# More places for the residual in the tail, its output pairs dealt anew, and the last two tiles one by one

## The diff under test

The tail's `xr` places grow from five to eight; the three new ones lie over `q1` and `ckv4`, which the scores read last. The first four tail loads are issued before the store of pair 10 in place of after the store of the last attention pair, three more once all scores are done, and later loads run six pairs ahead in place of three. The pairs in the tail are dealt to its units anew (3, 3, 3, 3, 4, 2 become 3, 4, 4, 4, 2). The last pair, (15, 1), is cut into its two tiles, each with its own projection, Silu, multiplication, addition and store; tile 30 goes behind unit 62, and tile 31 alone stands behind unit 63.

```
--- before.py
+++ after.py
@@ -79,9 +79,13 @@
         assert f_step[n] > max(unit_end.get(4 * n + 2, 0), m_step[2 * n + 1]) + 1
 
     tail = [(UT, 16, NKI, [("d", 3, 0)])]
-    for i, fs in ((1, ((0, 1), (1, 1), (2, 1))), (2, ((3, 1), (4, 1), (5, 1))), (3, ((6, 1), (7, 1), (8, 1))),
-                  (4, ((9, 1), (10, 1), (11, 1))), (5, ((12, 1), (13, 1), (14, 0), (14, 1))), (6, ((15, 0), (15, 1)))):
+    for i, fs in ((1, ((0, 1), (1, 1), (2, 1))), (2, ((3, 1), (4, 1), (5, 1), (14, 0))),
+                  (3, ((6, 1), (7, 1), (8, 1), (9, 1))), (4, ((10, 1), (11, 1), (12, 1), (13, 1))), (5, ((14, 1), (15, 0)))):
         tail.append((UT + i, 0, NKI, [("f", n, c) for n, c in fs]))
+
+    LAST = ("f", 15, 1)
+    tail[-1][3].append(("h", 0, 1))
+    tail.append((UT + 6, 0, NKI, [("h", 1, 1)]))
 
     order = []
     for u in range(STEPS):
@@ -89,13 +93,13 @@
     for blk in tail:
         order += blk[3]
     pair = {e: i for i, e in enumerate(order)}
-    finals = [e for e in order if e[0] == "f"]
+    finals = [e for e in order if e[0] == "f"] + [LAST]
     fin_no = {e: i for i, e in enumerate(finals)}
     NB = sum(e[0] == "f" for u in range(STEPS) for e in extra_at[u])
 
     def xbuf(i):
 
-        return (i % 2, i // 2) if i < NB else (2 + (i - NB) % 5, (i - NB) // 5)
+        return (i % 2, i // 2) if i < NB else (2 + (i - NB) % 8, (i - NB) // 8)
 
 
     done_order = [("o", unit, 0) for unit in (0, 1, 2, 3, 4, 6, 5, 7, 8)]
@@ -138,6 +142,10 @@
         sbuf = lambda name, shape, dt: sbw(es, name, shape, dt)
         xb = sbuf("xb", [128, KT * T], BF16)
         bwr = sbuf("bwr", [128, 2 * NKI * 128], BF16)
+
+        es_k = ExitStack()
+        xr_k = [sbw(es_k, "xr%d" % i, [128, 2 * CH], F32) for i in range(7, 10)]
+        es_k.close()
         q1 = sbuf("q1", [128, 8 * CH], BF16)
         ckv4 = sbuf("ckv4", [128, 2 * T], BF16)
         kaug = sbuf("kaug", [128, 16 * 56], BF16)
@@ -193,7 +201,7 @@
         es_tail = ExitStack()
         xr += [sbw(es_tail, "xr%d" % i, [128, 2 * CH], F32) for i in range(2, 6)]
         tbuf2 = sbw(es_tail, "tbuf2", [128, 2 * CH], F32)
-        xr += [sbw(es_tail, "xr6", [128, 2 * CH], F32)]
+        xr += [sbw(es_tail, "xr6", [128, 2 * CH], F32)] + xr_k
         es_tail.close()
         es2 = ExitStack()
         wor = sbw(es2, "wor", [128, 2 * 16 * 256], BF16)
@@ -216,8 +224,8 @@
         d_bp = [[sem("d_b%dp%d" % (mo, i)) for i in range(4)] for mo in range(4)]
         d_bw = [sem("d_bw0"), sem("d_bw1")]
         d_wo = [sem("d_wo0"), sem("d_wo1")]
-        d_xr = [sem("d_xr%d" % i) for i in range(7)]
-        d_out = [sem("d_out%d" % i) for i in range(7)]
+        d_xr = [sem("d_xr%d" % i) for i in range(10)]
+        d_out = [sem("d_out%d" % i) for i in range(10)]
 
         p_cs, p_bc, p_tr, p_rs, p_raw = sem("p_cs"), sem("p_bc"), sem("p_tr"), sem("p_rs"), [sem("p_raw0"), sem("p_raw1")]
         p_st, p_sto, p_q, p_gx, p_ka = sem("p_st"), sem("p_sto"), sem("p_q"), sem("p_gx"), sem("p_ka")
@@ -405,6 +413,8 @@
                 t.wait_ge(v_m, n + 1)
             elif kind == "d":
                 t.wait_ge(v_dc, n + 1)
+            elif kind == "h":
+                t.wait_ge(v_u, 2 * fin_no[LAST] + n + 1)
             else:
                 t.wait_ge(v_u, 2 * fin_no[order[i - 3]] + 2)
 
@@ -451,6 +461,15 @@
                 pair_free(t, e)
                 t.matmul(pair_bank(e, 0), sel2[:, :], tbuf[:, 0:CH], start=True, stop=True,
                          skip_group_check=True).then_inc(p_d, 1)
+            elif kind == "h":
+
+                t.wait_ge(v_m, KT)
+                pair_free(t, e)
+                for hf in range(2):
+                    mm = t.matmul(pair_bank(e, 0), mbuf[:, hf * D + (30 + n) * 128:hf * D + (31 + n) * 128],
+                                  abuf[:, hf * T + c * CH:hf * T + (c + 1) * CH],
+                                  start=(hf == 0), stop=(hf == 1), skip_group_check=True)
+                mm.then_inc(p_f, 1)
             else:
 
                 t.wait_ge(v_a, 2 * c + 2)
@@ -787,6 +806,11 @@
                 for e in extras:
                     if e[0] == "f":
                         tanh(e)
+                    elif e[0] == "h":
+                        i, b = fin_no[LAST], e[1]
+                        s.wait_ge(v_f, 2 * (30 + b) + 2)
+                        s.wait_ge(v_o, tb_last(i) + 1)
+                        s.activation(tb(i)[:, b * CH:(b + 1) * CH], fslot(30 + b, 1), AF.Silu).then_inc(a_th, 1)
 
 
         def centre(v, c, kt):
@@ -856,6 +880,18 @@
                 c_, hf = divmod(n, 2)
                 v.tensor_tensor(abuf[:, hf * T + c_ * CH:hf * T + (c_ + 1) * CH], tbuf[:, 0:CH], tbuf[:, CH:2 * CH],
                                 ALU.mult).then_inc(v_a, 1)
+            elif kind == "h":
+
+                i = fin_no[LAST]
+                w = tb(i)[:, n * CH:(n + 1) * CH]
+                v.wait_ge(a_th, i + n + 1)
+                v.wait_ge(p_f, i + n + 1)
+                v.scalar_tensor_tensor(w, src, boh[:, 30 + n:31 + n], w, ALU.add, ALU.mult).then_inc(v_u, 1)
+                v.wait_ge(v_u, 2 * i + n + 1)
+                k, used = xbuf(i)
+                v.wait_ge(d_xr[k], 16 * (used + 1))
+                x = xr[k][:, n * CH:(n + 1) * CH]
+                v.scalar_tensor_tensor(x, w, 2.0, x, ALU.mult, ALU.add).then_inc(v_o, 1)
             else:
 
                 i = fin_no[e]
@@ -1053,22 +1089,35 @@
             res_load(0)
             res_load(1)
             for i in range(NB):
+                if i == NB - 4:
+
+                    sy.wait_ge(p_m, KT)
+                    for j in range(NB, NB + 4):
+                        res_load(j)
+                if i == NB - 1:
+
+                    sy.wait_ge(p_sc, 2 * STEPS)
+                    for j in range(NB + 5, NB + 8):
+                        res_load(j)
                 out_store(i)
                 if i + 2 < NB:
                     res_load(i + 2)
 
-            sy.wait_ge(p_m, KT)
-            for i in range(NB, NB + 4):
-                res_load(i)
-
             sy.wait_ge(p_av, STEPS)
             res_load(NB + 4)
-            for i in range(NB, len(finals)):
+            for i in range(NB, len(finals) - 1):
                 out_store(i)
-                if i >= NB + 2 and i + 3 < len(finals):
-                    res_load(i + 3)
-            for k in range(7):
-                sy.wait_ge(d_out[k], 16 * (1 + max(xbuf(i)[1] for i in range(len(finals)) if xbuf(i)[0] == k)))
+                if i >= NB + 2 and i + 6 < len(finals):
+                    res_load(i + 6)
+
+            i = len(finals) - 1
+            k, _ = xbuf(i)
+            for b in range(2):
+                sy.wait_ge(v_o, i + b + 1)
+                sy.dma_start(out=dout.ap()[30 + b][:, tok(1)], in_=xr[k][:, b * CH:(b + 1) * CH]).then_inc(d_out[k], 16)
+            for j in range(10):
+                n = max(xbuf(i)[1] for i in range(len(finals)) if xbuf(i)[0] == j) + 1 + (j == k)
+                sy.wait_ge(d_out[j], 16 * n)
 
         with nc.Block() as block:
             block.gpsimd(prog_gpsimd)
```

## The program it belongs to

```
xn = layernorm(x)                          # (4, 2048, 4096), no scale or shift
q  = ((xn @ Wq_d + bq_d) @ W_qk + b_qk)    # 32 heads, 4 wide, through 12 latents
kv = xn @ Wkv_d + bkv_d                    # 4 latents, shared by the heads
s  = softmax(q @ kv.T / 2) @ (kv @ Wv_u + bv_u) @ Wo + bo
g  = silu(xn @ base_W.T + lora_out)        # 28 experts of rank 8, top 2 of the gate
out = x + s * g
```

## Where the time went without the edit

| | |
|---|---|
| measured, median of 3 runs (range) | 855.39 us (853.29 to 855.93) |
| the profiled execution: its time, and its span | 853.32 us, 851.8 us |
| PE / ACT / VectorE (DVE) busy over the span | 93% / 71% / 31% |
| granted TensorE clock, mean of each core | 0.986 to 0.994 |
| chain that ended last, by engine | PE 74%, DMA 12%, issue 5%, ACT 4%, DVE 4% |
| tail loads, xr<-xT_own from 764 us: count, median to landing | 18, 8.3 us |
| tail stores, outT<-xr from 764 us: count, median to landing | 19, 6.6 us |

### One profiled run, no edit

One profiled execution on the slowest core, in us unless ns is written; L12 is line 12 of the kernel. 1 busy time (PEld: TensorE's weight loads), 2 busy tenths in 40 slices (PEclk: granted clock), 3 DMA queues, 4 the chain that ended last, 5 costly groups with the idle time before them and its releaser, 6 DMA issues.

```text
span 851.8 us, 15556 instructions; the slowest of 8 cores (843.4 to 851.8 us)
## 1 busy us (share of the span) xinstructions
PE 792.5 (93%) x5584; PEld 294.9 (35%) x5584; DVE 260.1 (31%) x362; ACT 606.1 (71%) x628; POOL 81.4 (10%) x157
## 2 busy tenths in 40 slices
PE   1988999999999999999999999999999999999894
PEld 0333443333333333333333333333333333334342
DVE  1000359943311112111001323231422222236687
ACT  2444366478888897888988778888878888892231
POOL 4236113000000000000000000000000000000000
PEclk9999999999999999999999999999999999999998
DMA  8999999880787777677888868995432354537898
GB/s 122 160 165 163 163 164 162 149 139 15 139 152 131 125 132 130 125 138 135 150 151 158 154 138 156 179 187 141 127 78 40 77 139 92 114 78 191 222 317 289
DMA packets 40041, 123.26 MB, mean 145 GB/s; under 512 B 4096, under 2 KB 5504, under 8 KB 32288
## 3 DMA queue, kind: packets, MB, share of 16 engines
q0 software_dynamic: 21840, 88.55, 62.3%
q1 hardware_dynamic: 18128, 33.71, 12.2%
HBM read 194.01 MB, written 16.78 MB: 247 GB/s over the span
## 4 chain that ended last, share of the span: by engine, by line
PE 74%; DMA 12%; issue 5%; ACT 4%; DVE 4%; POOL 0%; DVEq 0%; ACTq 0%; SPq 0%; POOLq 0%
PE arena L369 48%; PE arena L479 9%; PE arena L496 8%; DMA xb<-xT_own 5%; ACT pbuf L784 4%; DMA xr<-xT_own 4%; DMA bw<-bwl 3%; PE arena L461 2%; PE arena L444 2%; DVE xb L796 1%; PE arena L506 1%; PE arena L514 1%; DMA outT<-xr 1%; DVE tbuf L870 1%; DVE xr L878 1%
## 5 line engine op out<-in xcount | busy, mean ns | idle before, releaser
L784 ACT ACTIVATE pbuf<-arena 128x1024 bf16<-128x1024 f32 x512 | 490.7, 1024 | 97.0 <-PE arena L479 92.2
L369 PE MATMUL arena<-xb,bwr 128*128 128x512 bf16 x1920 | 473.9, 382 | 10.3 <-DVE fb L801 8.0
L369 PEld LDWEIGHTS arena<-xb,bwr 128*128 128x128 bf16 x1920 | 168.7, 98 | 261.8 <-issue 98.0
L801 DVE TENSOR_TENSOR fb<-arena,rstd 128x512 f16<-128x512 f32 x50 | 34.5, 691 | 273.8 <-PE arena L369 273.8
L479 PE MATMUL arena<-q,ckv 6*128 6x512 bf16 x1024 | 110.3, 384 | 4.4 <-ACT pbuf L784 4.0
L496 PE MATMUL arena<-pbuf,kaug 128*32 128x512 bf16 x1024 | 78.8, 384 | 0.0
L479 PEld LDWEIGHTS arena<-q,ckv 6*128 6x128 bf16 x1024 | 29.8, 91 | 118.6 <-issue 117.0
L699 ACT ACTIVATE xsq<-xb 128x1024 bf16<-128x1024 bf16 x32 | 33.7, 1056 | 41.1 <-DMA xb<-xT_own 38.5
L304 POOL DMA_DIRECT2D bwr<-bwl x28 | 14.8, 530 | 427.6 <-PE arena L369 416.9
L870 DVE SCALAR_TENSOR_TENSOR tbuf<-arena,boh,tbuf 128x512 f32<-128x512 f32 x64 | 45.0, 744 | 18.0 <-PE arena L461 18.0
L727 ACT ACTIVATE xsq<-xst 128x1024 bf16<-128x1024 bf16 x32 | 32.6, 1051 | 20.8 <-PE arena L507 11.5
(11 more groups left out here) (139 smaller groups left out, 426.6 us busy)
## 6 DMA issues: line engine op xcount, KB each, us to landing
wor<-wol POOLq DMA_DIRECT2D x32, 1024.0 KB, 14.1
bwr<-bwl POOLq DMA_DIRECT2D x28, 1088.0 KB, 10.8
xr<-xT_own SPq DMA_DIRECT2D x32, 512.0 KB, 7.7
outT<-xr SPq DMA_DIRECT2D x32, 512.0 KB, 6.5
xb<-xT_own POOLq DMA_DIRECT2D x32, 256.0 KB, 18.0
xst<-xT_oth POOLq DMA_DIRECT2D x32, 256.0 KB, 22.6
xst<-la POOLq DMA_DIRECT2D x4, 504.0 KB, 19.9
bwr<-bwl POOLq DMA_DIRECT2D x6, 256.0 KB, 22.9
```

The lines of the kernel that those rows point to most:

```text
L369: return t.matmul(bank(k), w, x, start=(ki == 0), stop=(ki == NKI - 1), skip_group_check=True)
L784: s.activation(pslot(u, half), bank(p, 2), AF.Exp).then_inc(a_exp, 1)
L801: v.tensor_tensor(fslot(mo, c), bank(k), rstd[:, tok(c)], ALU.mult).then_inc(v_f, 1)
```

## On the chip

Faster: a run takes 0.65% less time than it did.

The kernel after took 849.59 us (median of 10 runs) against 854.52 us for the kernel before beside it; the ratio is 0.9935, with a 95% interval of 0.992 to 0.9949. That is 5.5 us less (4.4 to 6.8). Forecast were 847.5 us from 855.39, 7.9 us less. In some executions one die shows a lower clock and the time is some per cent longer (901.29 us with 0.90 to 0.93 on four cores); the ratios, the traces and the means over cores here are of undisturbed executions.

What follows compares the result with a forecast made beforehand. The prediction took the tail from about 764 us to be bound by VectorE's waits for late residual loads on a saturated DMA. 7.3 + 3.3 - about 2.7 gave 8 us less: 847.5 us, range 843.5 to 853.

Steps and rivals of the forecast that it cites:

- The wait that ends last in the tail is VectorE's wait for a residual load: Tail, from about 764 us: VectorE stood waiting for a residual load issued at 797.11 that took 14.06 us.
- Moving four loads (2.1 MB at 282 GB/s, 7.4 us) out of the busy stretch: Tail: four loads of 0.52 MB go into the attention, taking 7.4 us of transfers out of the saturated stretch.
- TensorE gains 7.3 us when the waits go: Tail after unit 59: TensorE alone would reach the last scaling at 835.2 in place of 842.50 us, 7.3 us earlier.
- The end behind the last scaling shortens by 3.3 us: After the last scaling: one half tile remains, about 6 us in place of 9.3; 3.3 us in the sum.
- About 2.7 us is lost to VectorE's pace and to stores that queue: Tail: VectorE's 11.5 us against TensorE's 10.9, and stores queueing on a busy DMA, take about 2.7 us off the gain.
- 8 us less in all: Whole kernel: the gains in the tail less the losses make 8 us less, 847.5 us; chance of faster 0.85.
- The strongest way to the other side: Attention and tail: early loads hold up weight loads and SyncE's queue, stores pile up, 859 us; chance of slower 0.05.

## Afterwards

### Why the direction was right and the size too large

The main cause of the gain: with eight places each residual load in the tail is asked for six pairs ahead of its use in place of three, and that removes VectorE's waits for loads. With the places and their loads alone the kernel took 847.6 us, ratio 0.9911 (0.9878 to 0.9944): VectorE's waits fell from 9.9 us (mean of the eight cores) to zero, and the stretch from the tail's opening to the last scaling of a unit from 65.5 to 59.2 us. With the new dealing and the cut last pair alone it took 855.35 us, ratio 1.0013 (0.9996 to 1.003). The whole change, ratio 0.9935 (0.992 to 0.9949), can't be told from the places and loads alone.

VectorE turns out a pair every 2.7 us (two multiplications of 0.74 and an addition of 1.23 us), so three pairs are about 8 us. A tail load took 8.3 us in the median from issue to landing, and up to 14.06. The longest wait of the kernel before was for the load issued at 793.44, 7.2 us before VectorE came to it; it took 13.8 us (SyncE's issue of that load, then VectorE's addition of it and the next one, with their waits in brackets):

```profile
793.44 0.38 SPq L1044 DMA_DIRECT2D xr<-xT_own  x1
807.38 1.23 DVE L878 SCALAR_TENSOR_TENSOR xr<-tbuf,xr 128x1024 f32<-128x1024 f32 x1 [6.76 <-DMA xr<-xT_own]
811.27 1.22 DVE L878 SCALAR_TENSOR_TENSOR xr<-tbuf,xr 128x1024 f32<-128x1024 f32 x1 [0.75 <-DMA xr<-xT_own]
```

With eight places the ten loads of the tail were issued 9.5 to 18.1 us before their addition (slowest core, places and loads alone) and took 6.0 to 14.6; none was late. Six pairs would be 16 us, but most loads got less, for the store has to leave the place first. Places and look-ahead were not tried apart, and the places also put three loads (1.6 MB) ahead of the tail: which of the two counts more stays open. A limit in bytes is unlikely: from 820 to 840 us the DMA moved 345 GB/s with eight places (share 1.02) against 307 before (share 1.01).

Point by point:

- *The wait that ends last in the tail is VectorE's wait for a residual load.* Right. Taken away, TensorE's matmuls follow each other without a gap. The load of 14.06 us that the forecast named cost VectorE only 0.75 us, though; the long wait of 6.76 us was for the load before it.
- *Moving four loads (2.1 MB at 282 GB/s, 7.4 us) out of the busy stretch relieves it.* Wrong, though the figure came out close. These loads were not in that stretch: the kernel before issued its first five from 769.77 us on, where the DMA share was 0.55. Moved forward with five places they gave a ratio of 1.0003 (0.9984 to 1.0021); the whole change without moving them gave 0.9913. And with the places and their loads alone the DMA was as full as before, 15.72 against 15.71 MB from 790 to 845 us and a busy share of 1.00 from 800 to 820, while VectorE waited for no load. A full DMA was read as a DMA that sets the pace.
- *TensorE gains 7.3 us when the waits go.* About right: with the places and their loads alone, and the old dealing, the stretch it rules shortened by 6.3 us in the mean, to 59.2 us. The forecast was worked out on the slowest core, where it was 8.0 (67.2 to 59.2); three other cores had 3.2 to 4.4 to gain.
- *The end behind the last scaling shortens by 3.3 us.* Right in the mean: from 10.0 to 6.9 us, and to 6.0 with the last ten loads left out. On the slowest core it was too large: 9.3 to 7.6, 1.7 us.
- *About 2.7 us is lost to VectorE's pace and to stores that queue.* Right in size: with the places and their loads alone the stretch up to the last scaling was 59.2 us, with the whole change 61.7 in the mean, 2.5 more. With the last ten loads left out it was 61.0 on every core, so 1.8 of it come from the new dealing, which puts one pair and a half more there; unit follows unit after 11.5 us by VectorE's pace, as forecast, where TensorE alone would need 10.8. The other 0.7 are waits for loads. So the dealing and the cut give 2.9 us at the end, take 2.5 ahead of it, and add 0.4 to what the mean tail gains (6.8 against 6.4), too little to show in the times. The forecast had it so (3.3 less 2.7).
- *8 us less in all.* Too large: 5.5 us (4.4 to 6.8). The tail on its own was forecast to fall from 76.5 to 68.6 us and measured 68.6 in the mean; but the 76.5 was the slowest core's, and the mean came from 75.5, so the gain there is 6.8. The slowest core decides the time, and its tail took 70.1 us with the change: its end is 1.5 us longer than the 6 us forecast. In the profiled run its attention also began 3.1 us later than that of the slowest core before (0.9 later in the mean of the cores), in work that the change leaves as it was; why is not known. Over all runs the mean over the cores fell by 6.7 us (848.5 to 841.8) and the slowest core by 5.8 (853.2 to 847.4).
- *The strongest way to the other side: early loads hold up weight loads and stores.* It did not happen. The attention took 595.6 us against 595.4, and over all runs the mean over the cores is 841.8 us with the four loads moved forward and 841.7 without.

What the cut saves behind the last scaling depends on the DMA as well. With the last ten loads left out the store of a single tile (256 KB) landed after 2.0 us on the slowest core, with them after 4.3. The Trainium skill, "SBUF — State Buffer", section "The DMA setup-cost knee", gives every transfer a fixed cost of roughly 2 us that doesn't depend on its size; here 256 KB took 2.0 us with the bytes in it, so on this queue the fixed part is smaller. The same section remarks that its own measured points imply a smaller one than its fit.

### What to carry to other kernels

A DMA share of 1.00 does not say that bytes are the limit; ask how many uses ahead a load is issued, multiply by the time of one use, and compare that with the longest landing time, not the median; what the store needs to leave the place comes off it. Here three uses of 2.7 us did not cover loads of 8 to 14 us, and three more places, with the look-ahead that they allow, were worth nearly the whole gain (6.4 of 6.8 us of tail) while the DMA stayed full. Before adding two gains, check which engine rules after the first: work taken from behind the last step of one engine lands before it on another, which may by then be the pace.

### What the runs showed of the hardware

The granted clock fell after TensorE's long waits in this tail. From 800 to 820 us it was 0.91 in the kernel before, after TensorE had stood 4.1 us waiting for VectorE, and 1.00 with the places and their loads alone (cores 1, 3, 4 and 6), where TensorE stood for at most 0.2 us. Not every wait did it: with the four early loads and five places TensorE waited up to 1.4 us on core 4, and the clock stayed at 1.00. With the new dealing and the cut alone TensorE stood up to 6.6 us, and the row of 800 to 820 on its slowest core is

```profile
800.00:820.00 20.00, 11.87 (x39) 4.29 (x38) 10.74 (x14) 4.19 (x5) 0.00 (x0) 0.76 0.99 287
```

A mean of 0.76 is a stretch partly at 1.2 and partly at 2.4 GHz: cut finer, the clock is 1.00 from 800 to 807, 0.50 from 811 to 820 and 1.00 again from 823. In the chain of that kernel the next unit of 34 matmuls takes 9.27 us and not 7.34:

```profile
816.82 9.27 PE arena L377 x34
```

So a load that comes late costs its wait and then up to 1.9 us on the unit behind it.
